# Folding a projection into the convolution's weights, and one down product moved in the expert steps

### What is the reference?

```python
xn = layernorm(x)                                   # x: 4 x 1024 x 512
# mamba branch
xc, r = split(xn @ W_in, 2, axis=-1)                # W_in: 512 x 1024
xconv = causal_conv(xc, conv_w)                     # full 512 x 512 matrix at each of 4 taps
xs = xconv + conv_b;  u = silu(xs)
dbc = u @ W_x;  delta = softplus(dbc[..., :128] @ W_dt + b_dt);  B, C = rest of dbc
h = exp(delta * A) * h + delta * u * B;  y = sum_n(h * C)          # 1024 steps, 16 states
mamba = ((y + u * D) * silu(r)) @ W_out + xs
# expert branch: softmax router, top 2 of 8 experts, hidden size 1792
ffn = sum over the 2 experts of weight * (silu(xn @ w1) * (xn @ w3)) @ w2
out = x + mamba + ffn
```

### What does the change do?

In stage 1, TensorE now multiplies the x half of W_in (handed in transposed) with the four taps of the convolution's weights: after the transposes of each group two tiles of 128 x 512, four plain float32 products each. ScalarE rounds each tile to conv_hi, VectorE subtracts to conv_lo. The convolution's weights and W_in come in at the start of stage 1. The r half of W_in is split into wr_hi and wr_lo once. In stage 2 the token split is of xn itself (xn_hi, xn_lo), the convolution is fed from it, and the r product follows the convolution as 12 float32r products a job. A batch has 28 jobs instead of 36, the ring 7 banks instead of 6. The router's two counting products run after the fourth convolution job of batch 0. xn of the next batch is split after r's evictions. The logits are turned group by group. In the expert steps the down product of chunk 5 stands ahead of the first up product of the next step.

```diff
 # stage 1, TensorE
                     last.then_inc(tr_ready, 1)
+                eng.wait_ge(cw_in, 80)
+                for j in range(2):
+                    eng.wait_ge(fused_lo, g * 4 + i * 2 + j + 1)
+                    at = (i * 2 + j) * P
+                    for c in range(CC):
+                        last = eng.matmul(pw[j][:, :], w_xT[:, c, at:at + P],
+                                          conv_raw[:, g, c, :],
+                                          start=(c == 0), stop=(c == CC - 1))
+                    last.then_inc(fused, 1)
 # stage 1, ScalarE, at the end of a group
+                for j in range(2):
+                    eng.wait_ge(fused, g * 4 + i * 2 + j + 1)
+                    eng.activation(t.conv_hi[:, ds(g, 1), i * 2 + j, :].rearrange("p o n -> p (o n)"), pw[j][:, :],
+                                   ACT.Copy).then_inc(fused_hi, 1)
 # stage 1, VectorE, in the next group, between ve and the wait for sd
+                if low is not None:
+                    low_of_fused(*low)
 # stage 1, SyncE
-            eng.dma_start(t.W_in[:, :, :], d["W_in"].rearrange("(c p) n -> p c n", p=P)).then_inc(t.w_in, 16)
+            eng.dma_start(w_xT[:, :, :], d["W_in_xT"].rearrange("(c p) n -> p c n", p=P)).then_inc(cw_in, 16)
+            for k in range(KC):
+                eng.dma_start(conv_raw[:, k, :, :], d["conv_w"][k, :, :].rearrange("(c p) n -> p c n", p=P)).then_inc(cw_in, 16)
+            eng.dma_start(w_r[:, :, :], d["W_in"][:, DIN:2 * DIN].rearrange("(c p) n -> p c n", p=P)).then_inc(wr_in, 16)
 # stage 2, TensorE
-                eng.wait_ge(t.xn_in, b * 16 + 16)
-                for m in range(2 * CC):
-                    for h in range(NH):
-                        o = bank()
-                        for c in range(DC):
-                            last = eng.matmul(o[:, :], t.W_in[:, c, m * P:(m + 1) * P],
-                                              t.xn_b[:, c, h * HALF:(h + 1) * HALF], start=(c == 0), stop=(c == DC - 1))
-                        last.then_inc(bank_full, 1)
-                        q += 1
+                eng.wait_ge(halo, 2)
+                eng.wait_ge(xl_ready, b * DC + DC)
                 for m, h in pieces:
                     o = bank()
-                    if m == 0 and h == 0:
-                        eng.wait_ge(cw_lo, KC * CC)
-                        eng.wait_ge(xl_ready, b * 8 + 8 + 8)
                     for k in range(KC):
-                        for c in range(CC):
-                            for p, (w, x) in enumerate(((conv_hi, xc_hi), (conv_hi, xc_lo), (conv_lo, xc_hi))):
+                        for c in range(DC):
+                            for p, (w, x) in enumerate(((t.conv_hi, xn_hi), (t.conv_hi, xn_lo), (t.conv_lo, xn_hi))):
...
+                    if q == 4:
+                        with eng.If(b < 1):
+                            rank()
+                for m, h in pieces:
+                    o = bank()
+                    at = KC - 1 + h * HALF
+                    for c in range(DC):
+                        for p, (w, x) in enumerate(((t.wr_hi, xn_hi), (t.wr_hi, xn_lo), (t.wr_lo, xn_hi))):
+                            last = eng.matmul(o[:, :], w[:, c, m * P:(m + 1) * P], x[:, c, at:at + HALF],
+                                              start=(c == 0 and p == 0), stop=(c == DC - 1 and p == 2))
                     last.then_inc(bank_full, 1)
                     q += 1
 # stage 2, ScalarE (high) and VectorE (low), for batch b
+            def high(b):
+
+                eng.wait_ge(t.xn_in, b * 16 + 16)
+                for c in range(DC):
+                    eng.activation(xn_hi[:, c, KC - 1:], t.xn_b[:, c, :], ACT.Copy).then_inc(xh_ready, 1)
+            def low(b):
+
+                for c in range(DC):
+                    eng.wait_ge(xh_ready, b * DC + c + 1)
+                    eng.tensor_tensor(xn_lo[:, c, KC - 1:], t.xn_b[:, c, :], xn_hi[:, c, KC - 1:].bitcast(F32),
+                                      ALU.subtract).then_inc(xl_ready, 1)
 # stage 3
     ORDER = [("up", 3), ("down", 0), ("up", 4), ("down", 1), ("turn", 0), ("up", 5), ("down", 2), ("up", 6), ("down", 3),
-             ("down", 4), ("next up", 0), ("down", 5), ("next up", 1), ("down", 6), ("next up", 2)]
+             ("down", 4), ("down", 5), ("next up", 0), ("down", 6), ("next up", 1), ("next up", 2)]
```

More of the change, by code:

```diff
@@ L76, in norm_and_route_logits @@
         sem = lambda n: ctx.enter_context(nc.semaphore(n))
-        xnT = sb("xnT", [P, DC, TOKENS])
+        xnT = sb("xnT", [P, DC, 2, HALF])
+        conv_raw = sb("conv_raw", [P, KC, CC, DIN])
+        w_xT = sb("W_in_xT", [P, CC, DM])
+        w_r = t.xn_b[:, 0:2, :].rearrange("p a (c n) -> p (a c) n", n=DIN)
         xin = [sb(f"xin{i}", [P, GT, DM]) for i in range(2)]
@@ L86, in norm_and_route_logits @@
         rs = sb("ln_rstd", [P, GT])
-        lgT = sb("logits_T", [E, TOKENS])
-        plg = [ctx.enter_context(nc.psum_tensor(f"plg{i}", [P, HALF], F32)) for i in range(2)]
+        lgT = sb("logits_T", [E, 2, HALF])
+        plg = ctx.enter_context(nc.psum_tensor("plg", [P, HALF], F32))
+        pw = [ctx.enter_context(nc.psum_tensor(f"pw{i}", [P, HALF], F32)) for i in range(2)]
         ptr = [ctx.enter_context(nc.psum_tensor(f"ptr{i}", [P, HALF], F32)) for i in range(4)]
@@ L102, in norm_and_route_logits @@
         consts = sem("consts1")
+        cw_in = sem("cw_in")
+        wr_in = sem("wr_in")
+        wr_hi = sem("wr_hi")
+        wr_lo = sem("wr_lo")
+        fused = sem("fused")
+        fused_hi = sem("fused_hi")
+        fused_lo = sem("fused_lo")
         ys_filled = sem("ys_filled")
-        zero_row = sb("zero_row", [P, DM])
+        zero_row = t.hot[:, :, :, :].rearrange("p k i e -> p (k i e)")
         x_v = d["x"].rearrange("(g t p) c -> g p t c", p=P, t=GT)
@@ L107, in norm_and_route_logits, with one_behind @@
         block = ctx.enter_context(nc.Block())
-        def one_behind(eng, group, logits):
+        def one_behind(eng, group, logits, then=None):
             group(0, 0)
+            if then:
+                then()
             with eng.Fori(0, NG // 2 - 1) as g:
@@ L139, in _ @@
                 eng.wait_ge(xnT_stored[i], 32)
+            eng.wait_ge(wr_lo, 1)
             eng.dma_start(t.xn_b[:, :, :], d["xnT"][0:1, :, :, :].rearrange("o p c n -> (o p) c n")).then_inc(t.xn_in, 16)
@@ L143, in _, with low_of_fused, group @@
         def _(eng):
-            def group(g, i):
+            eng.sem_inc(fused_lo, 2)
+            def low_of_fused(g, i):
+                for j in range(2):
+                    eng.wait_ge(fused_hi, g * 4 + i * 2 + j + 1)
+                    eng.tensor_tensor(t.conv_lo[:, ds(g, 1), i * 2 + j, :].rearrange("p o n -> p (o n)"), pw[j][:, :],
+                                      t.conv_hi[:, ds(g, 1), i * 2 + j, :].rearrange("p o n -> p (o n)").bitcast(F32),
+                                      ALU.subtract).then_inc(fused_lo, 1)
+            def group(g, i, low):
                 base = g * (2 * (GT + 6)) + i * (GT + 6)
@@ L172, in group @@
                                              ALU.subtract, ALU.mult).then_inc(xn_ready, 1)
-            with eng.Fori(0, NG // 2) as g:
-                for i in range(2):
-                    group(g, i)
+            group(0, 0, None)
+            eng.wait_ge(wr_hi, 1)
+            eng.tensor_tensor(t.wr_lo[:, :, :], w_r[:, :, :], t.wr_hi[:, :, :].bitcast(F32), ALU.subtract).then_inc(wr_lo, 1)
+            with eng.Fori(0, NG // 2 - 1) as g:
+                group(g, 1, (g, 0))
+                group(g + 1, 0, (g, 1))
+            group(NG // 2 - 1, 1, (NG // 2 - 1, 0))
+            low_of_fused(NG // 2 - 1, 1)
+            eng.wait_ge(fused_lo, 2 * NG + 2)
+            eng.wait_ge(wr_lo, 1)
         @block.gpsimd
@@ L192, in _ @@
             eng.memset(t.zero_ids[:, :], 0).then_inc(t.const_ready, 1)
-            eng.memset(zero_row[:, :], 0.0).then_inc(t.const_ready, 1)
+            eng.memset(zero_row, 0.0).then_inc(t.const_ready, 1)
             eng.wait_ge(t.const_ready, 6)
@@ L200, in _ @@
                 eng.dma_start(d["ys"][tile:tile + 1, :, :].rearrange("o (s p) n -> (o p) s n", p=P),
[L201 removed]
+                              bcast(zero_row.unsqueeze(1), [P, SH, DM])).then_inc(ys_filled, 16)
             for name in ("ud", "sr"):
                 eng.dma_start(d[name][0:1, :, :, :].rearrange("o p c (s n) -> (o p) (c s) n", n=DM),
[L204 removed]
+                              bcast(zero_row.unsqueeze(1), [P, 2 * SEQ // DM, DM])).then_inc(ys_filled, 16)
             eng.wait_ge(ys_filled, (NT - TOKENS * TOP // SLOTS + 2) * 16)
@@ L213, in group, with high_of_r @@
                 eng.dma_start(xn_v[ds(g * 2 + i, 1)].rearrange("o p t c -> (o p) t c"), xno[i][:, :, :]).then_inc(xn_stored[i], 16)
+                eng.wait_ge(xnT_stored[i], g * 16 + 16)
                 for c in range(DC):
                     eng.wait_ge(tr_ready, (g * 2 + i) * 4 + c + 1 + 8)
```

(136 more changed lines are left out.)

2 lines of the change are left out of this document (removed).

### What does the profiler show before the change?

How to read it: one execution, slowest core, us unless ns; L and a number is a source line. 1 busy time by engine, 2 the same in 40 slices (tenths; PEclk the granted TensorE clock), 3 DMA queues, 4 the chain that set the end, 5 groups by cost and what they waited for, 6 DMA issues and landing times. The chain is left out here.

```text
span 3356.1 us, 61761 instructions
## 1 busy us (share of the span) xinstructions
PE 3069.9 (91%) x18320; PEld 2573.6 (77%) x18321; DVE 2334.6 (70%) x3074; ACT 1126.8 (34%) x1929; POOL 708.2 (21%) x827
## 2 busy tenths in 40 slices
PE   5598989989399999999999999999999999999979
PEld 3265655647289898898898898989898988989845
DVE  5513223141499899999989989898999989864234
ACT  2203112120344343443444444434343444433200
POOL 0250000000022222222222222223322222221144
PEclk8799999999699999999999999999999999999989
DMA  9412121121559797897887898879697978963189
GB/s 332 152 48 88 59 81 66 69 78 47 179 157 242 195 241 183 240 257 179 236 247 192 234 242 204 229 211 237 178 267 181 234 211 225 238 169 115 33 290 323
DMA packets 304908, 619.93 MB, mean 185 GB/s; under 512 B 27716, under 2 KB 175684, under 8 KB 268904
## 3 DMA queue, kind: packets, MB, share of 16 engines
q0 software_dynamic: 63088, 260.20, 33.9%
q1 hardware_dynamic: 228728, 334.16, 30.2%
q10 hardware_dynamic: 13056, 25.17, 2.0%
HBM read 364.54 MB, written 254.89 MB: 185 GB/s over the span
## 5 line engine op out<-in xcount | busy, mean ns | idle before, releaser
L1012 PE MATMUL ph<-x_hi,w_hi 128*128 128x256 f32 x3944 | 1133.2, 287 | 68.4 <-DVE x_lo L1181 57.4
L1012 PE MATMUL ph<-x_lo,w_hi 128*128 128x256 f32 x3944 | 1123.1, 285 | 0.0
L1012 PE MATMUL ph<-x_hi,w_lo 128*128 128x256 f32 x3944 | 1123.1, 285 | 0.0
L1012 PEld LDWEIGHTS ph<-x_hi,w_hi 128*128 128x128 f32 x3944 | 762.8, 193 | 102.1 <-issue 80.6
L1012 PEld LDWEIGHTS ph<-x_lo,w_hi 128*128 128x128 f32 x3944 | 763.5, 194 | 11.6
L1012 PEld LDWEIGHTS ph<-x_hi,w_lo 128*128 128x128 f32 x3944 | 763.1, 193 | 0.0
L1215 DVE TENSOR_TENSOR_SCAN h_states<-dA,h_states 128x1024 f32<-128x1024 f32 x256 | 585.1, 2286 | 8.3
L1026 PE MATMUL po<-w_hi,h_hi 128*128 128x512 f32 x980 | 389.2, 397 | 19.7 <-DVE h_lo L1197 19.7
L1078 ACT ACTIVATE h_hi<-hidden 128x256 fp32r<-128x256 f32 x490 | 203.3, 415 | 554.6 <-DVE hidden L1192 546.9
L1026 PE MATMUL po<-w_lo,h_hi 128*128 128x512 f32 x980 | 386.8, 395 | 0.0
L1026 PE MATMUL po<-w_hi,h_lo 128*128 128x512 f32 x980 | 381.9, 390 | 0.0
(11 more groups left out here) (186 smaller groups left out, 3915.6 us busy)
## 6 DMA issues: line engine op xcount, KB each, us to landing
bc<-bc_d SPq DMA_DIRECT2D x130, 1024.0 KB, 6.0
ud_d<-h_states POOLq DMA_DIRECT2D x128, 1024.0 KB, 9.8
w_raw<-in_w SPq DMA_DIRECT2D x336, 256.0 KB, 7.6
ys_d<-og POOLq DMA_DIRECT2D x70, 512.0 KB, 6.0
xin<-in_x SPq DMA_DIRECT2D x8, 1024.0 KB, 9.3
xn_d<-xno ACTq DMA_DIRECT2D x8, 1024.0 KB, 10.2
xnT_d<-xnT ACTq DMA_DIRECT2D x8, 1024.0 KB, 8.6
xn_b<-xnT_d SPq DMA_DIRECT2D x4, 2048.0 KB, 8.9
```

Of the source, the lines that this page charges most:

```text
L1012: last = eng.matmul(ph[RING4[f]][:, n * SLOTS:(n + 1) * SLOTS], w[f][:, at:at + P], x[:, c, :], start=(n == 0 and c == 0 and p == 0), stop ...
```

### How fast was the old version?

| | us |
|---|---|
| median of 3 runs (3361.85 to 3364.03) | 3362.71 |
| profiled execution | 3357.61 |
| its span in the trace | 3356.1 |
| TensorE busy | 3069.9 (91%) |
| VectorE busy | 2334.6 (70%) |
| ScalarE busy | 1126.8 (34%) |
| stage 1, by the timeline | 0 to about 105 |
| the front on TensorE, by the timeline | about 123 to 850 |
| mean granted TensorE clock, 0 to 84 us | 0.83 |
| the same, 336 to 504 us (front) | 0.99 |
| the same, 1000 to 2500 us (expert steps) | 0.99 |
| DMA in the first of the page's 40 slices | 332 GB/s |

### What was predicted before the run?

TensorE was taken to set the front's pace, and stage 1 to be a chain. From 3363 us, the front's net -138 and the expert steps' -20 gave about 3205; expected 3208 us, between 3178 and 3242.

### Did it help?

Faster: a run takes 4.1% less time than it did.

The changed kernel takes 3223.49 us (median of 4 runs, 3222.28 to 3224.85) against 3363.37 us before (4 runs): ratio 0.9587, 95% interval 0.9572 to 0.9601, 139.9 us less. The profiled execution of the changed kernel took 3224.85 us; that of the kernel before took 3357.61 us, some 6 us under its own median, so the two traces differ by 132.7 us only.

A forecast was written before the change was run, and what follows sets the result against it.

The forecast's parts named there:

- The front: TensorE's four batches of W_in, convolution, W_x and W_dt: -199 us, netting -138 after the later start gives back 61.
- u's evictions: In the front, W_x's wait for u, 8.0 us in three batches, falls behind the r products: 11 us.
- Stage 1: Chain of transposes, logits, copy and next square root, lengthened by fused products and weight loads; stage 2 begins near 177 us, not 107.
- the fused products: In stage 1 ahead of the logits: 16 passes of 0.448 us, 7.2 us in each of 8 groups, 58 us.
- the early loads: In stage 1, group 0 must wait for 5 MB of weights, about 12 us estimated from 332 GB/s.
- The split of xn in front of the convolution: At the start of stage 2, some 8 us more, so the convolution starts near 186 us.
- The moved down product: In the expert steps, chunk 5's down product fills about 0.7 us of each of 29 waits for x_lo: -20 us.
- the rival: Slower ending from stage 1 and the expert steps, about 3398 us; chance of slower 0.02.
- The slower outcome at 3398 us: Fused products at lower clock in stage 1, +65; unfinished h_lo in some 72 expert steps, +108 instead of -20; chance 0.02.

### Why was the prediction nearly right?

The prediction was 3208 us (3178 to 3242), 155 us less than before; the kernel took 3223.49 us, 139.9 us less. The main cause of the gain is work and waits taken out of TensorE's front: from the end of stage 1 to the last W_dt product TensorE needs 541.8 us instead of 749.2, 207.4 us less. Stage 1 gives 77.8 us of that back. The two traces differ by 132.7 us: 129.7 at the end of the front, and 3 behind it.

**The front, right in mechanism and size.** The prediction replaced 277 us (W_in's passes and the waits before them) by 89 us of r products and took 11 us for u's evictions, now hidden behind r: -199 us from the first product of the front on. By the traces the front's products run from 124.65 to 854.5 us before and from 191.3 to 724.8 us after, 196 us less; the other 11 of the 207.4 us lie ahead of the first product, where a wait of 17.6 us for the routing's mask is gone and one of 8.3 us for the split of xn is new. In the rows this is the x half's passes (half of 229.3 us, 115 us), the r half's cheaper passes (115 us became 89), and 58 us of waits (47.4 us before W_in, 10.6 us for u). Some 8 of the 229.3 us are slow passes and not work, an estimate from the run with plain r products, where 256 passes of this kind took 110.5 us. Two runs bear the account out. With the r products in plain float32 again the front ended 21.5 us later and the kernel took 16 to 20 us more, so passes count one for one. With the r products ahead of the convolution, same work in another order, the kernel took 81 us more: 63.5 us of waits for VectorE's evictions and 17 us of passes at a lower clock. So where r stands matters more than its format: behind the convolution, whose jobs last 11 us each, it hides VectorE's and ScalarE's work, and in front of it TensorE runs into every one of those evictions. That run kept the ring of 7 banks, so the larger ring alone does not remove the waits; whether 6 banks would have done behind the convolution was not run.

The Trainium skill, FP8 and Floating Point Precision, section TensorE Precision Notes, says that true FP32 takes four passes through the array. The traces here agree about in price: a plain float32 product of 512 columns takes two recorded passes of 0.43 us each, a float32r product one of 0.234 us, a ratio of 3.7.

**Stage 1, right in mechanism, one term too few.** The prediction put the fused products into the chain from group to group, 7.2 us in each of eight groups, and 12 us for the early loads: 70 us. It was 77.8 us. From the second group on each group takes 7.0 us longer than before on the mean (18.6 us instead of 11.6), close to the forecast. The fused products are busy for 61.4 us instead of 58: in every second group they ran at a granted clock of 0.86 on the mean and took 8.16 us, against 7.03 us at full clock in the others. With one of the four products of each tile the kernel took 45 to 47 us less and the front ended 45.2 us earlier, so three quarters of the fused work cost 45 us and the whole about 60, as an estimate.

The wait for the convolution's weights was 12.7 us, as estimated, but that is partly luck: 5 MB at 332 GB/s are about 16 us, and the working gives no reason for 12. The term that was put at nothing is the split of the r half. TensorE's wait for the second group's transposes grew from 5.01 to 12.22 us (first line of before, the others of the changed kernel):

```profile
22.17 3.67 PE L249 MATMUL ptr<-ident,xno 128*128 128x128 f32 x16 [5.01 <-DVE xno L171]
```

```profile
41.27 2.29 DVE L203 TENSOR_TENSOR W_r_lo<-xn_b,W_r_hi 128x2048 fp32r<-128x2048 f32 x1 [27.86 <-ACT W_r_hi L267]
43.48 2.46 DVE L174 BATCH_NORM_STATS2 ln_stats<-xin 128x6 f32<-128x512 f32 x4
51.03 3.31 PE L291 MATMUL ptr<-ident,xno 128*128 128x128 f32 x16 [12.22 <-DVE xno L198]
```

VectorE sat idle for 27.86 us until ScalarE had rounded the r half, behind the fused products of the first group, and only then began the second group's statistics. Those 7 us are read from the trace; no run moved the split. The split of xn in front of the convolution took 8.3 us, 8 were forecast. So the convolution began at 191.3 us instead of the forecast 186.

**The moved down product, the step that failed in size.** The prediction read TensorE's 29 waits for x_lo (the low half of the next step's tokens, written by VectorE) in the expert steps, 57.4 us, and let the down product of chunk 5 fill 0.7 us of each: -20 us. The new order alone, on the kernel before, gave 8.7 us (4 to 13); the old order put back into the changed kernel cost 6 to 9 us. The wait did not get shorter, it moved: 57.4 us for x_lo and 19.7 us for h_lo (the low half of the hidden values) became none and 79.1 us. In a step with freshly loaded weights VectorE has hardly a gap, and TensorE waits for whatever VectorE writes next. VectorE and TensorE in such a step of the changed kernel (timeline):

```profile
1361.40 1.76 DVE L1237 TENSOR_TENSOR w_lo<-w_raw,w_hi 128x1536 fp32r<-128x1536 f32 x1 [0.76 <-ACT w_hi L1121]
1363.08 2.29 DVE L1281 TENSOR_TENSOR_SCAN h_states<-dA,h_states 128x1024 f32<-128x1024 f32 x1
1365.28 0.40 DVE L1291 SCALAR_TENSOR_TENSOR y_piece<-y_piece,sr_now 128x256 f32<-128x256 f32 x1
1365.60 0.42 DVE L1263 TENSOR_TENSOR h_lo<-hidden,h_hi 128x256 fp32r<-128x256 f32 x1
1365.93 1.28 DVE L1247 TENSOR_TENSOR x_lo<-px,x_hi 128x512 fp32r<-128x512 f32 x2
```

```profile
1366.07 0.50 PE L1092 MATMUL po<-w_hi,h_hi 128*128 128x512 f32 x1 [2.81 <-DVE h_lo L1263]
```

TensorE starts chunk 5's down product as h_lo is done, after 2.81 us of waiting; x_lo follows at once and is waited for no more, but VectorE is no earlier with the next thing. VectorE's last gap before that was 0.76 us, for ScalarE. That it is VectorE's load was shown by leaving out half of one of its products in the scan: the kernel took 3169.52 us, 51 to 54 us less, and the wait for h_lo fell to 40.5 us. The lesson for the reading: where a wait of TensorE ends with an instruction of an engine that has next to no idle time of its own, reordering TensorE mostly moves the wait.

The Trainium skill, Perfetto Trace Analysis, section Optimization Strategy, says that kernels can have regimes between which the most-contended engine changes. The busy shares of the kernel before do not show such a change by themselves: TensorE is the busier engine in the front (336 to 504 us, 93% against VectorE's 27%) and in the expert steps (1000 to 2500 us, 96% against 91%). What shows it is the run with less work on VectorE: half of one scan product left out there took 51 to 54 us off the kernel.

Of the 8.7 us, about 3 are seen in the traces: in the last step the down products now end ahead of two up products instead of one, and stage 4's wait for its first load is 25.2 to 26.4 us in the traces with the new order and 28.3 and 28.5 us in the two with the old one. Where the rest lies stays open: between the first and the last up product the executions differ by more (2273.6 and 2279.0 us with the old order, 2264.2 to 2274.9 us with the new one, at full VectorE load).

**The range and the rival.** Without the 20 us for the order the prediction's sum is 3225 us, closer to the measured time than with them; the range was wide enough to hold the term that failed. The slower outcome at 3398 us wanted every fused product at the lower clock and a new wait of 1.5 us in each step. The granted clock from the first fused products to the end of stage 1 was 0.83 to 0.88 on the mean of a stretch, and the moved wait came in place of the old one, not on top of it.

### What carries over to other kernels?

Folding one linear map into the weights of the next pays when the product it removes runs on every batch and the product that makes the folded weights runs once; price the fold where it stands, since in a latency chain from group to group its passes count in full. Between a pass and the pass that needs its evicted result, put work that needs neither, and let the longest jobs come where the most evictions are due: with r moved from behind the convolution to ahead of it the kernel took 81 us more. Before reordering one engine around a wait, look whether the engine that ends the wait has idle time just before: if not, take work off that engine. When work is moved into an earlier stage, follow what its operands' own preparation holds up on the other engines: the split of the r half cost some 7 us that nobody had priced.

### What did the runs show of the hardware?

A wait in the middle of dense TensorE work could cost more than its length. With the r products ahead of the convolution, the granted clock of the 7 us after a wait of 6.6 us was 0.66 on the mean, and after one of 6.9 us 0.70, against 1.00 before the first of them; 63.5 us of waits in that front came with another 17 us of slow passes. After shorter waits it was not always so. The kernel before waited four times for u, 2.7 us each: after the last of these waits the W_x passes ran at 0.80 on the mean, after the first three at 1.00. With r ahead of the convolution two of the four such waits were followed by W_x passes at 0.80 and two by passes at 1.00. In the changed kernel, which does not wait there, no W_x pass took over 617 ns, against 592 ns in the median.
